# A graph network on one core: the first two message chunks matched in pairs, and a bias of three columns through TensorE

## The diff under test

Four things. (1) In chunks 0 and 1 the scatter groups are pairs of columns, so `cross` is made and used only within a pair (7 of 19 pairs of columns). (2) In chunk 0, the match for chunk 1 and TensorE's rows for it move to where they stand in the other chunks. (3) `z` is summed in place in PSUM, and the buffer is given back after the second operation, not the first. (4) In the node update the first group of three columns of each full chunk gets its bias by a matmul of one row of ones with the bias row; VectorE then does ReLU and residual for these columns in one operation from PSUM, and the closing operation covers the other seven columns.

```diff
+    def groups_of(c):
+        return [(j, 2) for j in range(0, EC, 2)] if isinstance(c, int) and c < 2 else tgroups
+
+    def together(c, j, i):
+        return any(j0 <= j < i < j0 + n for j0, n in groups_of(c))
...
-                for j, n in tgroups:
+                for j, n in groups_of(c):
                     add_group(c, b, j, n)
...
-                        for a in range(i):
+                        for a in [a for a in range(i) if together(c, j0 + a, j)]:
                             ins = v.scalar_tensor_tensor(out=cross[b][:, pair_at[j0 + a, j], :], in0=ps_r[:, a * P:(a + 1) * P],
...
-                opening = isinstance(c, int) and c == 0
-                if after and not opening:
+                if after:
                     match(c + 1, 1 - b)
...
-                    v.tensor_tensor(z[:, js, 0:D], z[:, js, 0:D], ps_q[g % 2][:, 0:n * D].rearrange("p (j f) -> p j f", j=n),
-                                    op=ALU.add).then_inc(q_kept, 1)
-                    v.wait_ge(q_kept, NT * c + g + 1)
-                    v.scalar_tensor_tensor(out=z[:, js, 0:D], in0=z[:, js, 0:D], scalar=0.0,
+                    zs = ps_q[g % 2][:, 0:n * D].rearrange("p (j f) -> p j f", j=n)
+                    v.tensor_tensor(zs, z[:, js, 0:D], zs, op=ALU.add).then_inc(q_summed, 1)
+                    v.wait_ge(q_summed, NT * c + g + 1)
+                    v.scalar_tensor_tensor(out=z[:, js, 0:D], in0=zs, scalar=0.0,
                                            in1=k.w2[:, :].unsqueeze(1).to_broadcast([P, n, D]), op0=ALU.max,
-                                           op1=ALU.mult).then_inc(step, 1)
+                                           op1=ALU.mult).then_inc(q_kept, 1)
...
-                if opening:
-                    match(c + 1, 1 - b)
...
-                    if g == 1 and after and not opening:
+                    if g == 1 and after:
                         rows_of_keys(c + 1, 1 - b)
...
-                        later = [a for a in range(j + i + 1, EC) if (j + i, a) in pair_at]
+                        later = [a for a in range(j + i + 1, EC) if together(c, j + i, a)]
...
-                if opening:
-                    rows_of_keys(c + 1, 1 - b)
...
+    def straight(ch, g):
+        return g == 0 and ch.parts == P
...
+                if straight(ch, g):
+                    x = x1[ch.buf][:, j:j + n, 0:D]
+                    v.scalar_tensor_tensor(out=x, in0=ps_y[b][:, 0:n * D].rearrange("p (j f) -> p j f", j=n), scalar=0.0,
+                                           in1=x, op0=ALU.max, op1=ALU.add).then_inc(y_done, 1)
+                    return
...
-                x = x1[ch.buf][0:ch.parts, 0:ch.tiles, 0:D]
+                js = slice(NGROUP if straight(ch, 0) else 0, ch.tiles)
+                x = x1[ch.buf][0:ch.parts, js, 0:D]
...
+                if straight(ch, g):
+                    pe.matmul(ps_y[b][:, 0:n * D], k.ones[0:1, :], bias_row[:, :, :].rearrange("p j f -> p (j f)"),
+                              start=True, stop=False)
                 for i in range(n):
                     y = ps_y[b][0:p, i * D:(i + 1) * D]
-                    ins = pe.matmul(y, turned[b][:, i, 0:p], k.wl[:, :], start=True, stop=True)
+                    ins = pe.matmul(y, turned[b][:, i, 0:p], k.wl[:, :], start=not straight(ch, g),
+                                    stop=i == n - 1 or not straight(ch, g))
```

More of the change, by code:

```diff
@@ L1490, in messages @@
         m.sem("me_v_done"), m.sem("me_v_kept"), m.sem("me_out_free"))
-    STEPS = 4 + NT
+    STEPS = 4
+    q_summed = m.sem("me_q_summed")
     halves = pairs.rearrange("n (two f) -> (n two) f", two=2)
@@ L1650, in chunk @@
                     v.wait_ge(q_done, NT * c + g + 1)
-                    v.tensor_tensor(z[:, js, 0:D], z[:, js, 0:D], ps_q[g % 2][:, 0:n * D].rearrange("p (j f) -> p j f", j=n),
-                                    op=ALU.add).then_inc(q_kept, 1)
-                    v.wait_ge(q_kept, NT * c + g + 1)
-                    v.scalar_tensor_tensor(out=z[:, js, 0:D], in0=z[:, js, 0:D], scalar=0.0,
+                    zs = ps_q[g % 2][:, 0:n * D].rearrange("p (j f) -> p j f", j=n)
+                    v.tensor_tensor(zs, z[:, js, 0:D], zs, op=ALU.add).then_inc(q_summed, 1)
+                    v.wait_ge(q_summed, NT * c + g + 1)
+                    v.scalar_tensor_tensor(out=z[:, js, 0:D], in0=zs, scalar=0.0,
                                            in1=k.w2[:, :].unsqueeze(1).to_broadcast([P, n, D]), op0=ALU.max,
-                                           op1=ALU.mult).then_inc(step, 1)
-                at(4 + NT)
+                                           op1=ALU.mult).then_inc(q_kept, 1)
+                v.wait_ge(q_kept, NT * (c + 1))
                 v.tensor_reduce(logit[:, :], z[:, :, 0:D], AX.X, ALU.add).then_inc(dotted, 1)
@@ L1770, in nodes_out @@
     stored = m.sems("no_stored", NB_OUT)
+    bias_row = m.sb("no_bias_row", [1, NGROUP, D])
+    row_done = m.sem("no_row_done")
     biased, norm_done = m.sem("no_biased"), m.sem("no_norm_done")
@@ L1812, in finish @@
                                 k.bl[0:ch.parts, :].unsqueeze(1).to_broadcast([ch.parts, n, D]), op=ALU.add).then_inc(y_done, 1)
+            for j in range(NGROUP):
+                ins = v.tensor_copy(bias_row[:, j, :], k.bl[0:1, :])
+            ins.then_inc(row_done, 1)
             def settle(ch):
-                x = x1[ch.buf][0:ch.parts, 0:ch.tiles, 0:D]
+                js = slice(NGROUP if straight(ch, 0) else 0, ch.tiles)
+                x = x1[ch.buf][0:ch.parts, js, 0:D]
                 v.wait_ge(y_done, ch.c * NGROUPS + ch.groups())
-                v.scalar_tensor_tensor(out=x, in0=total[ch.buf][0:ch.parts, 0:ch.tiles, 0:D], scalar=0.0, in1=x,
+                v.scalar_tensor_tensor(out=x, in0=total[ch.buf][0:ch.parts, js, 0:D], scalar=0.0, in1=x,
                                        op0=ALU.max, op1=ALU.add).then_inc(res_done, 1)
@@ L1912, in body @@
                     multiply(now, g)
+            pe.wait_ge(row_done, 1)
             node_chunks(pe, body, lead=1, buffers=NB_OUT)
```

## What the kernel has to compute

```python
def _L1_gnn_ref(x, edge_index, W1, b1, W2, b2, Wl, bl):
    row, col = (edge_index[0], edge_index[1])
    xc = x[row]
    xn = x[col]
    h = jax.nn.relu(xc @ W1[:d] + xn @ W1[d:] + b1)
    mask = jax.nn.sigmoid(h @ W2 + b2)[:, 0]
    seg_sum = jax.ops.segment_sum(mask, row, num_segments=n)
    w = mask / (seg_sum[row] + 1e-09)
    agg = jax.ops.segment_sum(w[:, None] * xn, row, num_segments=n)
    deg = jax.ops.segment_sum(jnp.ones_like(mask), row, num_segments=n)
    out_emb = jnp.where((deg > 0)[:, None], 0.5 * x + 0.5 * agg, x)
    return jax.nn.relu(out_emb @ Wl + bl)
...
h = jnp.maximum(_layernorm(x, axis=-1), 0.0)
x = x + _L1_gnn_ref(h, edge_index, ...)
```

## Where the time went without the edit

| | before |
|---|---|
| median of 3 runs | 3063.55 us (3062.62 to 3064.24) |
| profiled execution, its own time | 3063.45 us |
| span of its profile | 3061.7 us |
| VectorE (DVE) busy | 2037.6 us (67%) |
| GpSimd (POOL) busy | 2152.3 us (70%) |
| TensorE (PE) busy | 1356.8 us (44%) |
| ScalarE (ACT) busy | 1194.6 us (39%) |
| scatter of messages, line 1523 | 392 of 1599 ns, 627.0 us |
| gather of `prod`, line 1515 | 392 of 977 ns, 383.0 us |
| first scatter of messages starts | 1570.44 us |
| last scatter of messages starts | 2810.29 us |

### One profiled run, no edit

The page is one execution under the profiler, slowest core; times in us unless marked ns, Lnnn a source line. Parts: engine busy times, 40 slices in busy tenths (PEclk is TensorE's granted clock), DMA queues, the critical chain, the costliest instruction groups (busy, mean ns, idle before and its releaser), DMA issues. The chain is left out here.

```text
span 3061.7 us, 37606 instructions
## 1 busy us (share of the span) xinstructions
PE 1356.8 (44%) x8926; PEld 1247.1 (41%) x8926; DVE 2037.6 (67%) x6464; ACT 1194.6 (39%) x2709; POOL 2152.3 (70%) x1973
## 2 busy tenths in 40 slices
PE   5888786222222222222245544444344444432666
PEld 5888786112111221111234443344344334421555
DVE  7877775787787776767656665555645555541999
ACT  5877775334333333333322221212121121212887
POOL 6777776777777777777776888888888888874000
PEclk9989986555655565555566666666667666665999
DMA  8999986434444444444343444444434444434996
GB/s 245 347 323 333 319 305 212 154 134 153 148 133 133 144 145 145 133 132 132 105 84 58 59 64 62 62 63 62 63 59 76 81 81 80 80 40 99 308 333 210
DMA packets 332488, 451.91 MB, mean 148 GB/s; under 512 B 43206, under 2 KB 272128, under 8 KB 327390
## 3 DMA queue, kind: packets, MB, share of 16 engines
q1 hardware_dynamic: 216542, 312.63, 30.3%
q0 software_dynamic: 113088, 137.57, 23.8%
q10 hardware_dynamic: 2752, 0.60, 0.1%
HBM read 209.19 MB, written 261.01 MB: 154 GB/s over the span
## 5 line engine op out<-in xcount | busy, mean ns | idle before, releaser
L1523 POOL DMA_INDIRECT sums<-me_out,me_to x392 | 627.0, 1599 | 151.0 <-issue 120.7
L1115 POOL DMA_INDIRECT node_pairs<-at_out,put_at x392 | 388.2, 990 | 119.4 <-issue 118.8
L1515 POOL DMA_INDIRECT me_prod<-node_pairs,me_at x392 | 383.0, 977 | 125.7 <-issue 118.6
L283 POOL DMA_INDIRECT at_src<-by_src,src_at x392 | 374.7, 956 | 130.6 <-issue 123.8
L706 POOL DMA_INDIRECT dst_rows<-in_x_dram,in_dst_at x392 | 373.5, 953 | 128.3 <-issue 115.5
L1401 PE MATMUL at_ps_t<-ident,at_h 128*128 128x128 f32 x392 | 102.3, 406 | 757.3 <-ACT at_h L1374 664.9
L1401 PEld LDWEIGHTS at_ps_t<-ident,at_h 128*128 128x128 f32 x392 | 72.0, 212 | 773.5 <-ACT at_h L1374 773.2
L1591 DVE SCALAR_TENSOR_TENSOR me_same<-me_ps_r,me_keys,upto 128x128 f32<-128x128 f32 x392 | 115.3, 348 | 340.0 <-PE me_ps_r L1712 330.6
L1747 PE MATMUL me_ps_v<-me_msg,me_same 128*128 128x130 f32 x784 | 168.5, 321 | 202.3 <-DVE me_msg L1664 202.3
L1736 PE MATMUL me_ps_q<-w_dst,me_turned 128*128 128x128 f32 x784 | 141.8, 345 | 196.5 <-DVE me_prod L1651 196.5
L1747 PEld LDWEIGHTS me_ps_v<-me_msg,me_same 128*128 128x128 f32 x784 | 137.8, 231 | 210.3 <-issue 180.1
(11 more groups left out here) (258 smaller groups left out, 4662.6 us busy)
## 6 DMA issues: line engine op xcount, KB each, us to landing
node_pairs<-pair_rows SPq DMA_DIRECT2D x39, 1300.0 KB, 7.8
at_dst<-by_dst SPq DMA_DIRECT2D x28, 924.0 KB, 8.7
by_src<-src_rows SPq DMA_DIRECT2D x39, 660.0 KB
by_dst<-dst_rows SPq DMA_DIRECT2D x39, 660.0 KB, 8.9
sums<-blank SPq DMA_DIRECT2D x28, 910.0 KB
no_total<-sums SPq DMA_DIRECT2D x39, 650.0 KB, 7.3
h_rev<-at_h SPq DMA_DIRECT2D x28, 896.0 KB, 3.7
me_h<-h_rev SPq DMA_DIRECT2D x196, 128.0 KB
```

The costliest lines, as they stand in the source:

```text
L283: pool.indirect_dma_start(self.rows[b][:, j, :], None, by_src[:, :], bass.IndirectOffsetOnAxis(self.at[b][:, j:j + 1], 0)).then_inc(self.p ...
L1115: pool.indirect_dma_start(pairs[:, :], bass.IndirectOffsetOnAxis(put_at[b][:, j:j + 1], 0), out_rows[b][:, j, :], None, bounds_check=N - 1 ...
L1515: pool.indirect_dma_start(prod[b][:, j, :], None, halves[:, :], bass.IndirectOffsetOnAxis(at_in[b][:, j:j + 1], 0)).then_inc(picked[b], 16)
L1523: pool.indirect_dma_start(sums[:, :], bass.IndirectOffsetOnAxis(at_out[b][:, i:i + 1], 0), out[b][:, i, :], None, compute_op=ALU.add).then ...
```

## Timing with the edit

Run time went down by 0.95%.

The changed kernel takes 3034.12 us (median of 4 runs, 3033.25 to 3035.49) where the kernel before took 3063.45 us (4 runs): ratio 0.9905, 95% interval 0.9893 to 0.9917. The forecast was 3040.5 us, in a range of 3034 to 3051 us. The span of the profiled execution fell by 28.5 us, from 3061.7 to 3033.2 us.

A forecast was written before the change was run, and what follows sets the result against it. VectorE was taken to bound the node update, GpSimd the messages after the opening. From 3063.5 us, 15 us for the node update and 8 us for the opening came off: 3040.5 us, 80% range 3034 to 3051.

The forecast's parts named there:

- the node update: Node update, bound by VectorE: bias matmul and a closing operation cut from 1280 to 896 columns save 15 us.
- 17 us at most: Node update: closing operation from 1.49 to about 1.05 us, 0.4 us less in each of 39 chunks.
- a deduction for ScalarE: Node update: ScalarE has 0.7 us to spare per chunk and copies later behind the bias matmul, so 15 us counted.
- 0.8 us in the median, as forecast: Node update: bias matmul of 384 columns costs TensorE 0.8 us per chunk, with 1.8 us to spare.
- The opening of the messages: Messages, chunks 0 and 1: first scatter some 5 us later, later two gaps close, net gain about 8 us.
- The sum kept in PSUM is off the path there: Messages after the opening: GpSimd is the bound, so keeping the sum in PSUM was given no gain.
- The forecast's way to a slower end: Six more landing waits of 2.55 us in each opening chunk, 30 us, and half the node gain: about 3078 us.
- halve the gain of the node update: Node update, slower case: bias matmul brings TensorE and ScalarE level with VectorE, halving the gain; part of about 3078 us.

## Afterwards

### Why the prediction was right, and where it was not

**Main cause.** The largest part of the 29.3 us is the node update, as forecast: there VectorE is busy 29.83 of every 30 us, and the bias matmul took 400 ns out of its closing operation, the one that does ReLU and residual (1493 to 1093 ns), in each of 39 chunks. With the bias matmul alone taken out again, the stretch from the last scatter to the end went from 238.37 to 251.43 us, where the kernel before had 251.41 us: 13.06 us.

**The size of that part.** The forecast counted 17 us at most, 15 us after a deduction for ScalarE. The 17 us came from a closing operation of 1.05 us; it took 1.09 us, and 39 times 400 ns are 15.6 us. ScalarE did not cost anything that shows: from the first closing operation to the last the saving is 15.3 us. So the deduction was for a cost that did not come, and that 15 us lay close to these 15.3 us is luck. The 2.2 us between 15.3 and 13.0 are at the stage's start, which the forecast left out: the first bias matmul stands ahead of the first product, and took 1.64 us at a granted clock of 0.50 (1.2 GHz), soon after TensorE had been idle for some 60 us; later ones take 0.8 us in the median, as forecast, and hide behind VectorE.

**The opening of the messages.** The forecast was a first scatter 5 us later and both later gaps closed, about 8 us in all. The first scatter came 2.5 us later, the gaps of 4.34 and 9.13 us closed, and to chunk 2's first scatter 9.2 us were gained. This term was right in mechanism and within 1.2 us in size. What the forecast did not see is that the moved match has no part in the gain: with the match of chunk 1 put back behind chunk 0 and the pairs kept, chunk 2's first scatter came 133.8 us behind the first gather, against 135.1 us with the move and 144.4 us before. That it is the pairs which make the opening shorter is what remains, since with the sum put back into SBUF it was 135.1 us as well; no run took the pairs back alone.

**The step that failed.** "The sum kept in PSUM is off the path there", said of the chunks behind the opening. VectorE's work is off the path there, but an operation can still hold up the engine that is on it. Of VectorE's two operations on each sum, the second (ReLU and the product with the weights) read both of its inputs from SBUF before, and a scatter that GpSimd started while it ran was held almost to its end: 1.7 to 2.1 us in place of 1.62, in 22 of the 28 chunks. A chunk took 44.67 us and takes 44.31 us now, 8.3 us over 23 chunks; 6.4 us of that are in the scatters and 1.8 us in the gathers, of which only about 0.5 us are traced to held ones. With the sum put back into SBUF and everything else left changed, the long scatters returned, 44.65 us per chunk, and the kernel took 3039.61 us against 3034.12. With only the first operation put back, so that the second still read its tile in PSUM, none was long and the period stayed at 44.36 us. So it is the two SBUF inputs of the second operation, not the write into SBUF, and not that the shorter opening shifted VectorE against GpSimd. This term was missing altogether; without its 8.3 us the time would have been about 3042 us, so the 3034.12 us lie at the very end of the forecast's range for a reason that it did not have.

The Trainium skill has a rule for this: on the page "SBUF — State Buffer", in the section "Who interferes with whom", it says that a VectorE instruction with two SBUF inputs contends with a GpSimd instruction that reads SBUF. The traces agree as far as the start of an indirect DMA goes: the 1.97 us scatter started with 0.46 us of such an instruction left, and the 1.63 us one with 0.51 us of an instruction left that had one SBUF input. The same section of the Trainium skill says of VectorE's 2-port modes that the loser is blocked for the whole instruction; for these two inputs the traces here show less, since a scatter that was already running was not made longer by such an instruction behind it.

**The other side.** The forecast's way to a slower end was six more landing waits of 2.55 us in each of the two chunks, 30 us. Pairs make seven groups out of four, so there were only three more places for such a wait in each chunk, about 15 us. None came: two gathers stand between the pairs, and the next scatter followed 0.30 to 0.41 us behind them in both chunks. Nor did TensorE and ScalarE halve the gain of the node update: VectorE stayed at 29.83 of 30 us, with TensorE at 26.59 and ScalarE at 29.00. The transfers did not cap it either: they went from 333 up to 362 GB/s.

### What to carry to other kernels

An engine off the path can still slow the one on it, and a profile shows it: compare the durations of one repeated operation on the bounding engine, and for each long one see which instruction of another engine was running at its start. Where GpSimd's indirect DMAs bound a stage, give VectorE's two-input operations beside them one input in PSUM if one is there anyway. When a change makes two edits for one gap, take each back alone: here the one that was taken back had brought nothing, and an opening is judged by when its second and third chunk start, not by which single gap closed.

### What the runs showed of the hardware

- An indirect DMA of GpSimd that started during the second operation on the sum, with both inputs in SBUF, was held until about 0.12 us before that operation's end (0.46 us left: 1.97 us; 0.58: 2.08; 0.31: 1.81; undisturbed 1.62). Gathers were held in the same way: two of the first 28 took 1.24 and 1.17 us in place of 0.95. During operations with one input in PSUM none was held: in the kernel before 28 scatters started during the scan of the messages, with up to 1.86 us of it left, and none took over 1.62 us.
- Two inputs are not the only way. With the match of chunk 1 put back, one scatter started with 0.22 us left of a VectorE copy of 128x128 from SBUF to SBUF and took 1.72 us. Why is open.
- One that was already running was not held. In the kernel before, this scatter had such an operation start and end within it and took its usual time (timeline of GpSimd and VectorE):

```profile
2031.47 1.58 POOL L1523 DMA_INDIRECT sums<-me_out,me_to  x1 [0.30 <-issue]
2031.89 0.69 DVE L1654 SCALAR_TENSOR_TENSOR me_prod<-me_prod,w 128x512 f32<-128x512 f32 x1
```

- In the one chunk of the kernel before where both started together, at 1761.38 us, the scatter took 1.63 us and VectorE's operation 0.73 in place of 0.69 us: neither held the other for long.
- After the change the node update has VectorE at 29.83, ScalarE at 29.00 and TensorE at 26.59 of 30 us, so, as an estimate from these shares, a further cut on VectorE alone has about 0.8 us in 30 to gain there before ScalarE bounds it.
